# Expert weights cast to bf16 in memory during attention: the second layer too, in smaller pieces

## Chip, cores and metric

One Trainium2 chip, 8 cores, one program on all of them. The time is in device microseconds (us) of the slowest core. Cores 0 to 3 are die 0, cores 4 to 7 die 1. Each core has engines of its own: TensorE (PE), VectorE (DVE), ScalarE (ACT), GpSimd (POOL), SyncE (SP), and 16 DMA engines.

## What is computed

The input x is (2, 8192, 1024) in f32. After a layer norm, an attention and a mixture of experts both read the normalised x, and both are added to x:

```
xn = layernorm(x)
x + attention(xn, w_qkv, w_o) + ffn(xn)

attention: 16 heads of 64, causal, scores / sqrt(1024), softmax, values, @ w_o
ffn:       xr = xn * rsqrt(mean(xn^2) + 1e-6) * rms_w
           scores = softmax(xr @ gate_w.T)           # 8 experts, top 1
           e = argmax, s = max
           y = silu(xr @ W1[e] + b1[e]) @ W2[e] + b2[e]
           result y * s
```

W1 is (8, 1024, 4096) and W2 (8, 4096, 1024), both f32: 134 MB each.

## The kernel before, in words

**Work of a core.** A core owns 2048 tokens of one batch element, 16 chunks of 128. Four cores share a batch element; each computes the keys and values of all its 8192 tokens itself. Nothing passes between the cores.

**Attention stage (block `att`).** Heads go in 8 pairs. A pair has 140 score units: a unit is a set of key blocks against 512 queries or fewer (L510 scores, L633 exp, L529 values). `Plan` writes the order out by hand as 1130 slots; slot 4 + u holds score unit u and the values of unit u - 3, and each engine walks through the same slots in order. The projections K, Q and V of pair p (L555, L559, L563) are spread over the units of pair p - 1. They read normalised x of 16 groups of 512 tokens. Groups are stored to `xnt_sp` in memory once and reread by SP for each pair from 1 on (L475: 1 MB each, 96 of them, three buffers; a reread is put in the slot in which the last use of its buffer ends, some 18 slots before its own use). Between slots 138 and 440 the router runs (loads of x at L482, stores of its bf16 form at L486), and 23 zero fills of `xsort_sp` (L459). Then the tokens are sorted by expert: SP loads chunk ch (`xload`, L495, slots 445 to 505, every fourth slot), and POOL scatters it to its rows (`scatter`, L413, slots 450 to 510). Four buffers are used in turn, so `xload` of chunk ch waits for the scatter of chunk ch - 4.

**Casts.** W1 is needed in bf16. POOL starts DMAs from memory to memory that read f32 and write bf16 to `w1qb` (L398). W1 lies as 4096 rows of 8192 elements, one row being a partition's share of a quarter of an expert's W1. A cast takes 128 whole rows: 4 MB read, 2 MB written, 32 casts in all. They are spread evenly from slot 64 to slot 954 (`CAST_FROM`, L163 to L165). A cast waits for the values of its slot (`s_pv`), and for the cast two before it. POOL's other work in this stage stands in the same queue: the loads of the projection weights of pairs 2 to 7 (L407, slots 81, 85, 284, 424, 564, 704; they are cast on the way; pair p needs them when pair p - 1's units begin, slot 4 + 140 (p - 1)) and the scatters.

**First gathers.** After the last slot POOL waits until all casts have landed (L423), and until seven pairs of scores and values and their projections are done, and all scatters. Then it gathers the first expert's W1 (four quarters, L430) and the first two quarters of W2 (L436), while pair 7 still runs.

**Expert stage (block `moe`).** 23 blocks of 128 sorted rows run one after the other; the core's 2048 tokens need 16 full blocks and up to seven more where experts don't fill theirs, and spare ones at the end. A block belongs to one expert. Each quarter q of an expert's W1 is one gather of 128 rows of 16 KB (bf16, from `w1qb`, L970), each quarter of W2 two gathers of 128 rows of 16 KB (f32, from the input `w2q`, cast to bf16 as they land in SBUF, L977). If a block has the same expert as the one before, its row numbers are out of bounds and nothing is moved. Each quarter has one buffer. A quarter's gather for block b waits until block b - 1 has used that buffer (`s_h` for W1, `s_w2d` for W2). The tile `pool` holds W1 and W2's quarters 0 and 1, `mw` those of W2's quarters 2 and 3. `mw` lies in attention's SBUF space and can only be filled when attention has ended. TensorE's order in a block: W1 quarter 0, transposes of the next block's x (L1032), W1 quarter 1, W2 quarter 0, W1 quarter 2, W2 quarter 1, W1 quarter 3, W2 quarters 2 and 3 (L1000 for W1, L1020 for W2). VectorE then copies the result out (L1113), and SP stores it.

**Tail.** 16 chunks: attention's output by `w_o` (L1055), plus the gathered expert rows times their score (L1120), plus x (L1128), stored to `out`.

Of the kernel before, what the change touches and what calls it, by code (L numbers as in the profile page):

```python
# [9 lines left out]
BF16 = mybir.dt.bfloat16  # L10
# [7 lines left out]
FF, NE = 4096, 8  # L18
# [17 lines left out]
ROUTE_STEPS = 13  # L36
NXA = 32
NQ1 = 4
NCAST = NQ1 * NE
CAST_FROM = 60  # L40


# [29 lines left out]
class Plan:  # L72


    def __init__(self):
# [87 lines left out]
        s0, s1 = u0 + CAST_FROM, u0 + per * (NPAIR - 1) - 30  # L163
        for ci in range(NCAST):
            self.slots[s0 + ci * (s1 - s0) // NCAST].items.append(("cast", ci))  # L165

# [67 lines left out]
def _build():  # L234
    nc = bass.Bass("TRN2", target_bir_lowering=False)
    DT = nc.dram_tensor
# [7 lines left out]
    w1q = DT("w1q", [NE * 4 * 128, 8 * 1024], F32, kind="ExternalInput").ap()  # L244
    w2q = DT("w2q", [NE * 4 * 256, 4 * 1024], F32, kind="ExternalInput").ap()
# [10 lines left out]
    ysort_sp = DT("ysort_sp", [NSLOT, D], F32, kind="Internal").ap()  # L256
    attnx_sp = DT("attnx_sp", [TOWN, D], F32, kind="Internal").ap()
    w1qb = DT("w1qb", [NE * 4 * 128, 8 * 1024], BF16, kind="Internal").ap()

    P = Plan()  # L260
    U = P.units
# [30 lines left out]
    W2S = [pool[:, (4 + q) * 8192:(5 + q) * 8192] for q in range(2)]  # L292
    YSV = [pool[:, 49152 + i * 2 * D:49152 + (i + 1) * 2 * D].bitcast(F32) for i in range(2)]

    sem = nc.alloc_semaphore
    s_gw1 = [sem(f"s_gw1_{q}") for q in range(4)]
    s_gw2 = [[sem(f"s_gw2_{q}_{h}") for h in range(2)] for q in range(4)]
    s_xsc = [sem(f"s_xscatter{i}") for i in range(4)]
    s_cast = [sem(f"s_weight_cast{i}") for i in range(2)]

    with ExitStack() as actx:
        Ea = actx.enter_context
# [86 lines left out]
        with nc.Block("att") as blk:  # L389
            @blk.gpsimd  # L390
            def _(g_):
                w = Waits(g_)

                def cast(ci):
                    if ci >= 2:
                        w.wait_ge(s_cast[ci % 2], 16 * (ci // 2))
                    r = (ci // NQ1 * 4 + ci % NQ1) * 128
                    g_.dma_start(w1qb[r:r + 128, :], w1q[r:r + 128, :]).then_inc(s_cast[ci % 2], 16)  # L398

                for p in range(2):  # L400
                    g_.dma_start(WP[p], wp[p * 128:(p + 1) * 128, :]).then_inc(s_w[p], 16)
                for si, sl in enumerate(P.slots):
                    for it in sl.items:
                        if it[0] == "wload":
                            p = it[1]
                            w.wait_ge(s_pj, P.fin[("V", p - 2, NG - 1)] + 1)
                            g_.dma_start(WP[p % 2], wp[p * 128:(p + 1) * 128, :]).then_inc(s_w[p % 2], 16)  # L407
                        elif it[0] == "scatter":
                            ch = it[1]
                            w.wait_ge(s_slot, 1)  # L410
                            w.wait_ge(s_zf, 16 * NB)
                            w.wait_ge(s_xch[ch % 4], 16 * (ch // 4 + 1))
                            g_.indirect_dma_start(  # L413
                                xsort_sp[:, :], IndirectOffsetOnAxis(slot_i[:, ch:ch + 1], 0),
                                XSB[ch % 4], None).then_inc(s_xsc[ch % 4], 16)
                        elif it[0] == "cast":
                            w.wait_ge(s_pv, sl.pv)
                            cast(it[1])

                last_row = g_.to_reg(NE * 512 - 1)  # L420
                u7 = P.per * (NPAIR - 1)
                for i in range(2):
                    w.wait_ge(s_cast[i], 16 * (NCAST // 2))  # L423
                w.wait_ge(s_qk, u7)
                w.wait_ge(s_pv, u7)
                w.wait_ge(s_pj, P.fin[P.use_last[NG * (NPAIR - 1) - 1]] + 1)
                for i in range(4):
                    w.wait_ge(s_xsc[i], 16 * (NCH // 4))
                for q in range(4):
                    g_.indirect_dma_start(W1S[q], None, w1qb[:, :],  # L430
                                          IndirectOffsetOnAxis(wi32[:, q * NB:q * NB + 1], 0),
                                          bounds_check=last_row, oob_is_err=False).then_inc(s_gw1[q], 16)
                last_half = g_.to_reg(NE * 1024 - 1)
                for q in range(2):
                    for h in range(2):
                        g_.indirect_dma_start(W2S[q][:, h * 4096:(h + 1) * 4096], None, w2q[:, :],  # L436
                                              IndirectOffsetOnAxis(wh32[h][:, q * NB:q * NB + 1], 0),
                                              bounds_check=last_half, oob_is_err=False).then_inc(s_gw2[q][h], 16)

# [457 lines left out]
    with ExitStack() as mctx:  # L897
        Em = mctx.enter_context
        w1s = W1S
        w2s = W2S + [Em(nc.sbuf_tensor(f"mw2{i}", [128, 8 * 1024], BF16))[:] for i in range(2, 4)]  # L900
# [18 lines left out]
        with nc.Block("moe") as blk:  # L919
# [32 lines left out]
            @blk.gpsimd  # L952
            def _(g_):
                last_row = g_.to_reg(NE * 512 - 1)
                last_half = g_.to_reg(NE * 1024 - 1)
                for b in range(NB):
                    if b == NB - 3:
                        g_.dma_start(wob[:], w_o_in).then_inc(s_wol, 16)
                    if b >= 2:
                        g_.wait_ge(s_silu, 32 * (b - 1))  # L960
                    g_.indirect_dma_start(b1blk[b % 2][:], None, b1r[:, :],
                                          IndirectOffsetOnAxis(b1i32[:, b:b + 1], 0)).then_inc(s_gb1[b % 2], 16)
                    for kind, q in ((1, 0), (1, 1), (2, 0), (1, 2), (2, 1), (1, 3), (2, 2), (2, 3)):
                        if b == 0 and (kind == 1 or q < 2):
                            continue
                        at = IndirectOffsetOnAxis(wi32[:, q * NB + b:q * NB + b + 1], 0)
                        if kind == 1:
                            if b >= 1:
                                g_.wait_ge(s_h, 32 * (b - 1) + 8 * (q + 1))
                            g_.indirect_dma_start(w1s[q], None, w1qb[:, :], at, bounds_check=last_row,  # L970
                                                  oob_is_err=False).then_inc(s_gw1[q], 16)
                        else:
                            for h in range(2):
                                if b >= 1:
                                    g_.wait_ge(s_w2d, 8 * (b - 1) + 2 * q + h + 1)
                                at = IndirectOffsetOnAxis(wh32[h][:, q * NB + b:q * NB + b + 1], 0)
                                g_.indirect_dma_start(w2s[q][:, h * 4096:(h + 1) * 4096], None, w2q[:, :], at,  # L977
                                                      bounds_check=last_half,
                                                      oob_is_err=False).then_inc(s_gw2[q][h], 16)
                g_.wait_ge(s_h, 32 * NB)  # L980
                for i in range(2):
                    g_.wait_ge(s_yst[i], 16 * ((NB + 1 - i) // 2))
                for tc in range(NCH):
                    if tc >= 4:
                        g_.wait_ge(s_yx, tc - 3)
                    g_.indirect_dma_start(YG[tc % 4], None, ysort_sp[:, :],
                                          IndirectOffsetOnAxis(slot_i[:, tc:tc + 1], 0)).then_inc(s_yg[tc % 4], 16)
# [214 lines left out]
```

## Time and profile before

| | us |
|---|---|
| median of 3 runs | 2616.9 |
| lowest and highest | 2608.64, 2640.58 |
| the profiled execution | 2640.58 |
| its span (core 3, the slowest) | 2640.1 |
| spans of cores 0 to 7 | 2626.0, 2622.0, 2615.8, 2640.1, 2565.3, 2598.9, 2587.5, 2604.9 |

The span runs from the first to the last instruction of a core. A time such as 1528 is counted from the span's start. In the page's bars the span is cut in 40 slices of 66 us, and a digit is the busy share in tenths. The GB/s of a DMA view count the bytes that land: for a DMA that casts f32 to bf16 the bytes read are twice that. The DMA share is the busy share of the core's 16 DMA engines.

### The profile page before, as it was taken

What the parts mean: (1) busy time and instruction counts of PE and PEld (TensorE: products, weight loads), DVE (VectorE), ACT (ScalarE), POOL (GpSimd) and SP (SyncE); (2) the same over time, 40 slices, a digit from 0 to 9 for tenths busy, and PEclk for the clock granted to TensorE, in tenths of its full rate; (3) what the DMA queues carried; (4) which work ended last, traced back from release to release, by engine and by line L of the source; (5) the groups of instructions that cost most, each with busy time, mean ns of one, the idle gap of its engine ahead of it and who ended that gap; (6) DMA issues with size and microseconds to landing.
All of it is one profiled execution on the core that took longest, in us unless ns stands there. A gap on an engine that the chain in (4) does not pass through costs nothing. (4 is left out here: it accounts for less than half of the span.)

```text
span 2640.1 us, 66976 instructions; the slowest of 8 cores (2565.3 to 2640.1 us)
## 1 busy us (share of the span) xinstructions
PE 2208.5 (84%) x26536; PEld 1466.2 (56%) x26536; DVE 700.9 (27%) x1795; ACT 1460.0 (55%) x1989; POOL 348.5 (13%) x376
## 2 busy tenths in 40 slices
PE   3768888788888978999999978797788787779997
PEld 2555645555555555566666644574465455446763
DVE  3446515345444223224232220200000000000006
ACT  3456787565666767788888889432232222223320
POOL 0000000000000110000000010242233233223421
PEclk9889999998999989999999989898888898889998
DMA  6544697878666897778767470358994988991229
GB/s 175 163 165 161 149 177 144 178 196 185 145 173 161 194 201 146 163 167 197 175 162 177 114 192 2 87 148 214 203 241 108 219 220 194 206 219 33 67 55 344
DMA packets 95956, 436.88 MB, mean 165 GB/s; under 512 B 34592, under 2 KB 35344, under 8 KB 66856
## 3 DMA queue, kind: packets, MB, share of 16 engines
q0 software_dynamic: 47920, 222.79, 42.8%
q1 hardware_dynamic: 47736, 209.80, 25.0%
q8 instruction: 223, 3.65, 0.6%
q14 instruction: 77, 0.63, 0.1%
HBM read 900.91 MB, written 118.75 MB: 386 GB/s over the span
## 5 line engine op out<-in xcount | busy, mean ns | idle before, releaser
L633 ACT ACTIVATE apt<-pss 128x1024 bf16<-128x1024 f32 (+1 forms) x1120 | 1096.1, 1009 | 359.9 <-PE pss L510 301.7
L1071 ACT ACTIVATE mhs<-mph,mb 128x128 bf16<-128x128 f32 x736 | 251.2, 367 | 626.1 <-PE mph L1000 600.6
L1000 PE MATMUL mph<-mxt,pool 128*128 128x128 bf16 x5888 | 370.3, 226 | 32.1 <-DMA pool<-w1qb,mwi 21.5
L1000 PEld LDWEIGHTS mph<-mxt,pool 128*128 128x128 bf16 x5888 | 358.4, 102 | 58.3 <-issue 45.7
L563 PE MATMUL psj<-pool 128*128 128x128 bf16 x4096 | 315.6, 226 | 53.5 <-ACT pool L654 23.8
L555 PE MATMUL psj<-pool 128*128 128x512 bf16 x1024 | 306.2, 399 | 36.9 <-ACT pool L654 10.2
L563 PEld LDWEIGHTS psj<-pool 128*128 128x128 bf16 x4096 | 243.4, 101 | 141.1 <-issue 140.2
L529 PE MATMUL pso<-avp,apt 128*128 128x65 bf16 x4352 | 234.0, 196 | 32.5 <-issue 22.7
L529 PEld LDWEIGHTS pso<-avp,apt 128*128 128x128 bf16 x4352 | 193.7, 99 | 108.7 <-issue 70.8
L510 PE MATMUL pss<-aqt,akt 64*128 64x512 bf16 (+3 forms) x1280 | 221.9, 362 | 33.2 <-ACT apt L633 31.3
L529 PE MATMUL pso<-pool,apt 128*128 128x65 bf16 x4352 | 230.6, 195 | 18.4 <-issue 16.0
L1020 PE MATMUL mpy<-mw,mhs 128*128 128x512 bf16 x736 | 190.6, 418 | 64.8 <-DMA mw<-w2q,mwh 64.8
L529 PEld LDWEIGHTS pso<-pool,apt 128*128 128x128 bf16 x4352 | 195.3, 99 | 86.4 <-issue 40.6
L510 PE MATMUL pss<-pool 64*128 64x512 bf16 (+3 forms) x1280 | 220.1, 360 | 12.6 <-ACT apt L633 9.1
L730 DVE TENSOR_TENSOR apt<-apt,acap 128x128 bf16<-128x128 bf16 (+2 forms) x704 | 147.7, 251 | 308.1 <-ACT apt L633 303.2
L1113 DVE COPY pool<-mpy 128x1024 f32<-128x1024 f32 x23 | 28.2, 1225 | 753.8 <-PE mpy L1020 753.8
L1020 PE MATMUL mpy<-pool,mhs 128*128 128x512 bf16 x736 | 181.5, 401 | 39.7 <-DMA pool<-w2q,mwh 39.7
L398 POOL DMA_DIRECT2D w1qb<-w1q x32 | 16.8, 525 | 1213.5 <-PE pso L529 1213.5
L1020 PEld LDWEIGHTS mpy<-mw,mhs 128*128 128x128 bf16 x736 | 74.1, 104 | 168.8 <-issue 102.1
L555 PEld LDWEIGHTS psj<-pool 128*128 128x128 bf16 x1024 | 69.2, 99 | 158.0 <-issue 135.2
L1020 PEld LDWEIGHTS mpy<-pool,mhs 128*128 128x128 bf16 x736 | 71.1, 101 | 136.4 <-issue 68.1
L970 POOL DMA_INDIRECT pool<-w1qb,mwi x88 | 87.3, 992 | 271.2 <-PE mph L1000 270.9
(125 smaller groups left out, 1521.8 us busy)
## 6 DMA issues: line engine op xcount, KB each, us to landing
pool<-xnt_sp SPq DMA_DIRECT2D x96, 1024.0 KB, 7.9
w1qb<-w1q POOLq DMA_DIRECT2D x32, 2048.0 KB, 18.8
pool<-x_str SPq DMA_DIRECT2D x96, 512.0 KB, 4.6
xnt_sp<-pool SPq DMA_DIRECT2D x16, 1024.0 KB, 6.6
ysort_sp<-pool SPq DMA_DIRECT2D x23, 512.0 KB
out<-pool SPq DMA_DIRECT2D x16, 512.0 KB
pool<-wp POOLq DMA_DIRECT2D x8, 768.0 KB, 14.0
xsort_sp<-OT SPq DMA_DIRECT2D x23, 256.0 KB, 13.0
```

The source lines that it names most:

```text
L398: g_.dma_start(w1qb[r:r + 128, :], w1q[r:r + 128, :]).then_inc(s_cast[ci % 2], 16)
L510: ins = t.matmul(ps_s[u % 2][:, h * 512 + i * x.w:h * 512 + (i + 1) * x.w], KT[x.p % 2][h * 64:(h + 1) * 64, kb * 128:(kb + 1) * 128], QT[ ...
L529: ins = t.matmul(ps_o[h][:, c * 65:(c + 1) * 65], PT[u % NPT][:, a:a + 128], VPv[x.p % 2][:, kb, h, 0:65], start=(x.first and c == 0), sto ...
L555: ins = t.matmul(ps[:], wv[:, cd, 128:256], xt[:, cd, :], start=(cd == 0), stop=(cd == 7))
L563: ins = t.matmul(ps[:, a * 128:(a + 1) * 128], xt[:, cd, a * 128:(a + 1) * 128], wv[:, cd, 256:384], start=(cd == 0), stop=(cd == 7))
L633: s.activation(PT[u % NPT][:].rearrange("p (h q) -> p h q", h=2)[:, :, 0:n], ps_s[u % 2][:].rearrange("p (h q) -> p h q", h=2)[:, :, 0:n], ...
L730: ins = v.tensor_tensor(pt[:, h], pt[:, h], cp, ALU.min)
L970: g_.indirect_dma_start(w1s[q], None, w1qb[:, :], at, bounds_check=last_row, oob_is_err=False).then_inc(s_gw1[q], 16)
L1000: ins = t.matmul(ps_h[nh % 4][:, 0:128], w1s[q][:, dc * 1024 + ffc * 128:dc * 1024 + ffc * 128 + 128], xsT[b % 2][:, dc * 128:(dc + 1) * 128],
L1020: ins = t.matmul(ps_y[:, dn * 512:(dn + 1) * 512], hsl[q][:, ffc * 128:(ffc + 1) * 128], w2s[q][:, ffc * 1024 + dn * 512:ffc * 1024 + (dn ...
L1071: s.activation(hsl[q][:, ffc * 128:(ffc + 1) * 128], ps_h[nh % 4][:, 0:128], AF.Silu, bias=b1blk[b % 2][:, q * 8 + ffc:q * 8 + ffc + 1]).t ...
L1113: v.tensor_copy(ysv[b % 2], ps_y[:]).then_inc(s_yev, 1)
```

## The change

The number of casts goes from 32 to 256. The first 128 make `w1qb`, the other 128 a new tensor `w2qb` with W2 in bf16. A cast takes 128 rows by 2048 columns, which is 8 KB of each row read and 4 KB written (1 MB read, 0.5 MB written in all). Four may be under way instead of two. They are spread over the same slots. Both gathers of W2 read `w2qb`; their rows of 4096 elements are then 8 KB. The wait ahead of the first gathers covers all 256.

```diff
-NCAST = NQ1 * NE
+NCAST = 8 * NQ1 * NE
...
+    w2qb = DT("w2qb", [NE * 4 * 256, 4 * 1024], BF16, kind="Internal").ap()
...
-    s_cast = [sem(f"s_weight_cast{i}") for i in range(2)]
+    s_cast = [sem(f"s_weight_cast{i}") for i in range(4)]
...
                 def cast(ci):
-                    if ci >= 2:
-                        w.wait_ge(s_cast[ci % 2], 16 * (ci // 2))
-                    r = (ci // NQ1 * 4 + ci % NQ1) * 128
-                    g_.dma_start(w1qb[r:r + 128, :], w1q[r:r + 128, :]).then_inc(s_cast[ci % 2], 16)
+                    if ci >= 4:
+                        w.wait_ge(s_cast[ci % 4], 16 * (ci // 4))
+                    if ci < NCAST // 2:
+                        dst, src, r, c = w1qb, w1q, ci // 4 * 128, ci % 4 * 2048
+                    else:
+                        k = ci - NCAST // 2
+                        dst, src, r, c = w2qb, w2q, k // 2 * 128, k % 2 * 2048
+                    g_.dma_start(dst[r:r + 128, c:c + 2048], src[r:r + 128, c:c + 2048]
+                                 ).then_inc(s_cast[ci % 4], 16)
...
-                for i in range(2):
-                    w.wait_ge(s_cast[i], 16 * (NCAST // 2))
+                for i in range(4):
+                    w.wait_ge(s_cast[i], 16 * (NCAST // 4))
...
-                        g_.indirect_dma_start(W2S[q][:, h * 4096:(h + 1) * 4096], None, w2q[:, :],
+                        g_.indirect_dma_start(W2S[q][:, h * 4096:(h + 1) * 4096], None, w2qb[:, :],
...
-                                g_.indirect_dma_start(w2s[q][:, h * 4096:(h + 1) * 4096], None, w2q[:, :], at,
+                                g_.indirect_dma_start(w2s[q][:, h * 4096:(h + 1) * 4096], None, w2qb[:, :], at,
```

## Rows read from the trace of the kernel before

**Rows 1.** The page: busy time, bars in 40 slices, shares of the chain.

```profile
PE 2208.5 (84%) x26536; PEld 1466.2 (56%) x26536; DVE 700.9 (27%) x1795; ACT 1460.0 (55%) x1989; POOL 348.5 (13%) x376
...
PE   3768888788888978999999978797788787779997
...
DMA  6544697878666897778767470358994988991229
...
DMA mw<-w2q,mwh 13%; PE mph L1000 9%; PE mpy L1020 8%; DMA out<-pool 1%; DMA pool<-x_str 1%; DMA mxr<-xsort_sp 1%; POOL mw L977 0%; DMA pool<-ysort_sp,msloti 0%; PE mpy L1013 0%; PE mpw L1032 0%; DVE pool L1120 0%; POOL pool L970 0%; DVE pool L1128 0%; ACT mhs L1071 0%
```

**Rows 2.** Chain in order of time, core 3: start us, us, what.

```profile
1668.77 3.73 DMA mxr<-xsort_sp
...
1856.26 47.96 DMA mw<-w2q,mwh
```

**Rows 3.** Timeline, VectorE, core 3, copies at L1113: start us, us, what, idle before.

```profile
1711.89 1.22 DVE L1113 COPY pool<-mpy 128x1024 f32<-128x1024 f32 x1 [25.68 <-PE mpy L1020]
1741.63 1.22 DVE L1113 COPY pool<-mpy 128x1024 f32<-128x1024 f32 x1 [24.23 <-PE mpy L1020]
1771.72 1.23 DVE L1113 COPY pool<-mpy 128x1024 f32<-128x1024 f32 x1 [24.60 <-PE mpy L1020]
1827.57 1.22 DVE L1113 COPY pool<-mpy 128x1024 f32<-128x1024 f32 x1 [50.44 <-PE mpy L1020]
...
2560.85 1.23 DVE L1113 COPY pool<-mpy 128x1024 f32<-128x1024 f32 x1 [27.52 <-PE mpy L1020]
```

**Rows 4.** Windows, cores 3 and 2: busy by engine, PEclk, DMA share, GB/s.

```profile
312.00:1480.00 1168.00, 1040.96 (x14196) 682.75 (x14195) 407.76 (x1142) 874.28 (x887) 35.61 (x54) 0.96 0.77 173
...
312.00:1480.00 1168.00, 1033.95 (x14339) 693.35 (x14440) 411.31 (x1148) 889.87 (x901) 35.74 (x54) 0.96 0.78 174
```

**Rows 5.** Windows, core 1: alone, then beside core 0.

```profile
1500.00:1504.00 4.00, 4.00 (x44) 2.22 (x42) 1.55 (x6) 3.86 (x5) 0.00 (x0) 0.50 1.03 442
...
1508.00:1528.00 20.00, 16.25 (x231) 9.46 (x230) 4.34 (x22) 19.95 (x24) 0.00 (x0) 1.00 1.01 166
```

**Rows 6.** Windows, core 0: beside core 1, then alone.

```profile
1508.00:1528.00 20.00, 13.85 (x147) 7.65 (x144) 3.81 (x13) 13.65 (x15) 2.17 (x3) 0.58 1.00 325
...
1532.00:1548.00 16.00, 12.87 (x186) 7.62 (x186) 6.30 (x27) 15.61 (x19) 0.00 (x0) 1.00 1.03 215
```

**Rows 7.** Windows while both cast: core 2, then core 3.

```profile
417.00:425.00 8.00, 7.96 (x118) 5.35 (x114) 3.63 (x13) 6.55 (x7) 0.00 (x0) 1.00 0.93 111
...
417.00:425.00 8.00, 7.96 (x116) 5.35 (x114) 3.63 (x12) 6.73 (x7) 0.00 (x0) 1.00 0.97 112
```

**Rows 8.** The page: DMA issues, KB each, median us to landing.

```profile
pool<-xnt_sp SPq DMA_DIRECT2D x96, 1024.0 KB, 7.9
w1qb<-w1q POOLq DMA_DIRECT2D x32, 2048.0 KB, 18.8
...
pool<-wp POOLq DMA_DIRECT2D x8, 768.0 KB, 14.0
```

**Rows 9.** Timeline, POOL, core 3: first cast, two late ones, first gather.

```profile
312.16 0.53 POOL L398 DMA_DIRECT2D w1qb<-w1q  x1 [309.29 <-PE pso L529]
...
1361.68 0.50 POOL L398 DMA_DIRECT2D w1qb<-w1q  x1 [30.33 <-PE pso L529]
...
1459.42 0.50 POOL L398 DMA_DIRECT2D w1qb<-w1q  x1 [30.60 <-PE pso L529]
1528.24 1.06 POOL L430 DMA_INDIRECT pool<-w1qb,mwi  x1 [68.32 <-PE pss L510]
```

**Rows 10.** Timeline, PE, core 3: a stop inside a group.

```profile
470.26 0.57 PE L529 MATMUL pso<-avp,apt 128*128 128x65 bf16 x7 [5.46 <-issue]
```

**Rows 11.** Waits, core 3, 312 to 1480 us: total, times, longest.

```profile
POOL xsort_sp L413 <- DMA pool<-xs_sp: 106.3, 11, 38.3
...
PE pso L529 <- issue: 38.7, 18, 5.5
...
PE psj L555 <- DMA pool<-xnt_sp: 6.2, 1, 6.2
```

## The prediction

> **What bounds the kernel now.** I read the page's busy bars first. TensorE is busy for 84% of the span, and in slices 28 to 36 its bar stands at 7 or 8 while the DMA bar, but for one slice, stands at 8 or 9. The chain that ended last agrees: 13% of the span is DMA of `mw<-w2q`, more than either group of matmuls has in it [rows 1]. So I went to the chain in order of time: inside one expert block stands a wait of 47.96 us for a gather of W2 [rows 2]. The VectorE copies at L1113 close each of the 23 blocks and give a clock for the stage. Blocks that keep their expert end 29.74 us apart (1711.89 to 1741.63); one that loads a new expert takes 55.85 us (1771.72 to 1827.57) [rows 3]. From the end of block 0 to that of block 22 pass 848.96 us; 22 blocks of 29.74 would be 654.3, so 194.7 us are waiting, in seven changes of expert. That is what the change can win.
>
> The attention stage before it looks bound by TensorE and ScalarE: from 312 to 1480 us the DMA share of core 3 is 0.77, so the queues seem to have a quarter to spare [rows 4]. But a share of engine time is not the memory's load, and here the prediction is decided. So I looked at cores 0 and 1 while they gather their first expert. Core 1 alone lands 442 GB/s in bf16 (1500 to 1504 us). From 1508 to 1528 core 0 is also gathering, in bf16 at 325, and core 1 has gone on to f32 rows landing at 166, which is 332 GB/s read: together 657. When core 1 is done, core 0's f32 gather lands at 215, or 430 read [rows 5, 6]. All at a DMA share of about 1. One core can draw 430 to 442 GB/s, but the pair shares some 657. Casts obey the same limit: cores 2 and 3 both cast around 417 to 425 us, landing 111 and 112 GB/s [rows 7]. Each byte landed by a cast is two read and one written, so that is 3 x 223 = 669. I take 663 GB/s a pair, reads and writes added.
>
> The Trainium skill ("HBM Reference", Specifications (TRN2)) says instead that two cores share about 716 GB/s. The rows above show 657 and 669 in this kernel. By 716 the casts below would end at 312 + 1085.6 MB / 716 GB/s = 1828 us and the kernel would gain and lose about the same; by the rows it loses. The rows decide.
>
> **The change, part by part.**
>
> *Gathers of W2 in bf16.* A change of expert moves 8.4 MB of W1 (bf16) and reads 16.8 MB of W2 (f32): 25.2 MB. At a core's half of the pair's rate, 332 GB/s, that is 75.8 us. The stall shown is 55.85 - 29.74 = 26.1, so about 49.7 us of load are hidden behind the blocks. With w2qb it is 16.8 MB: 50.6 us, so about 1 us remains. I allow 2 us for each of seven: 14 instead of 194.7, a gain of 180.7 us. At least 170 (3.5 us each), at most all 194.7. That a gather is priced by what it reads is in the same rows: with the partner active, 325 landed in bf16 against 166 from f32 [rows 5, 6]. POOL issues as many gathers as before.
>
> *The casts' traffic.* From 312 to 1480 us cores 3 and 2 land 173 and 174 GB/s, so 202.6 MB each in 1168 us [rows 4]. All 32 casts of 2 MB lie in this stretch [rows 8, 9]: 67.1 MB landed, but 201.3 MB of memory traffic, so 134.2 to add; the six weight loads of 768 KB in this stretch [rows 8] are cast too and add 4.7. That makes 341.5 MB a core, 585 GB/s a pair, 88% of 663. The memory is nearly full, although the engines' share is 0.77. W2's casts add the same 201.3 MB: 542.8 MB a core, 1085.6 a pair. At 663 GB/s this takes 1637 us. The first cast still goes out at 312 us (slot 64) [rows 9], so the last one lands at about 1949 us. The schedule wants it before 1480, and the expert stage began at 1668.77 [rows 2].
>
> *What waits for it.* POOL waits for all four cast semaphores before the first gather of W1 (issued at 1528 now [rows 9]); behind that wait stand the first expert's gathers and POOL's whole expert stage. So TensorE's expert stage can't start before 1949. Of the present lead, 141 us from 1528 to 1669, nothing is left: block 0 loads at memory speed, 2 us to issue, 50.6 for its 16.8 MB, 3.6 for the last sixteen matmuls. It ends at 2005 instead of 1711.9: +293 us.
>
> *Attention in between.* Casts are issued in order on POOL, 256 pieces over the same 890 slots, and from the first on they fall behind. Queued behind them on POOL are the scatters (slots 450 to 510) and the weight loads of pairs 4 to 7. The reload of sorted x on SP (`xload`) waits for a scatter four chunks back, and SP's rereads of x stand behind it. A reread is due some 18 slots after its issue and lands in 7.9 us [rows 8], so SP holds TensorE up there when POOL is late. The last weight load (slot 704) stands behind 184 of the 256 pieces, so it goes out near 312 + 0.72 x 1637 = 1490; pair 7 needs it in slot 844, which is at about 1364 now (the cast of slot 842 goes out at 1361.68 [rows 9]). The 304 us from there to the end of attention put that end at 1800 to 1860: later than now, but still under 1949, so this delay costs nothing by itself.
>
> *The pieces.* A cast is now 128 rows of 8 KB read and 4 KB written, with four in flight (6.3 MB of traffic, about 19 us at 332 GB/s), enough to keep the memory busy. Before, TensorE stops in the middle of one group of matmuls with no operand missing, 5.46 us at 470 us [rows 10]; over the casts' stretch such stops at L529 are 38.7 us in 18 waits, and one reread is 6.2 us late [rows 11]. I read them as program text and small loads queued behind a cast's large packets; smaller pieces may shorten them. What that could give is between nothing and some 60 us of attention, and the end of attention is off the path now. I cost it at 0. The 224 further issues of 0.5 us on POOL are hidden: POOL is 13% busy [rows 1].
>
> **Sum.** The profiled execution took 2640.6 us (span 2640.1). +293 for the start and end of block 0, -181 for the stalls: +112, 2753 us. The tail (79 us behind the last block) stays. This execution is 24 us above the median of 2616.9. If memory sets the end, what makes one execution's attention longer is swallowed, which would favour a few us less: I forecast 2750.
>
> **Rivals.**
> - *The memory gives more than the rows show.* Smaller, strided pieces may do better than contiguous 4 MB ones. At 712 GB/s a pair the casts end at 1837, and gain and loss cancel: 2640. From 737 on it would be faster by 2%. To hide all, with the casts done by 1616, it would take 833 and give 2460. Against it: all the rows with both cores at full share, read-only and mixed, lie at 657 to 669. For it: a single cast stretch supports the mixed figure, and part of the demand may lie before or after my window. The no-change case 0.12, faster 0.07. The figure of the Trainium skill (above) would be this rival.
> - *The queues lock.* At the scatters POOL waits for SP's reload and SP for POOL's scatter. POOL already waits 106.3 us there in 11 waits [rows 11]. If cast issue stops in them while the partner isn't using the memory, up to 80 us of memory time is lost, and smaller packets may lose some per cent more. Then 2830. Chance 0.13.
> - *A gather is priced by what it lands.* Then bf16 saves nothing and only the casts' cost remains: 2640 + 293 = 2930. Rows 5 and 6 speak against it: 0.01.
>
> **How the numbers follow.** The forecast, memory-bound casts at 640 to 690 GB/s a pair, has 0.67. At 690 they end at 1885, giving 2685; at 640 at 2008, giving 2810. With the lock above and the rival at 712 below, eight in ten lie in 2640 to 2835. Slower by over 2% (about what a measurement of this kernel can tell from no change), that is over 2669: 0.67 + 0.13 + 0.01 = 0.81. Within 2%: 0.12. Faster: 0.07.
>
> **What would show it.** Right: the windows of the attention stage show DMA share near 1 without a break from 312 us to about 1950; POOL's casts wait for earlier casts, the last issued near 1930; the first gather of W1 is released by a cast; TensorE is idle for tens of us before block 0, which takes over 50 us; later blocks with a new expert end 30 to 33 us apart. Wrong: the last cast lands before 1650, or the two cores of a pair together move clearly over 700 GB/s while casting; or changes of expert still cost over 10 us each, which would void the gain.

## The result, and the profile after

The changed kernel takes 2831.4 us, median of four runs (2821.2 to 2833.0), against 2617.6 for the kernel before: a ratio of 1.078, with a 95% interval of 1.071 to 1.085. It is slower by 7.8%. The profiled execution is set by core 3 again, with a span of 2831.4 us. In some executions of any of these kernels the cores of one die show a lower granted clock and the time is some per cent longer; ratios and intervals here are formed without them, the medians with them.

The page of the kernel after, against [rows 1, 8]: busy time of TensorE, its bar and that of DMA in 40 slices of 71 us, the chain's shares, and DMA issues with the median us to landing.

```profile
PE 2203.0 (78%) x26536; PEld 1468.9 (52%) x26536; DVE 701.3 (25%) x1795; ACT 1459.2 (52%) x1989; POOL 465.5 (16%) x600
...
PE   3778977555877873799999699871299999999996
...
DMA  6545799999999999999999999999738848882219
...
PE mph L1006 12%; PE mpy L1026 11%; DMA mw<-w2qb,mwh 1%; DMA out<-pool 1%; DMA pool<-x_str 1%; DMA mxr<-xsort_sp 0%; PE mpy L1019 0%; PE mpw L1038 0%; ACT mhs L1077 0%; DMA pool<-ysort_sp,msloti 0%; DVE pool L1126 0%; DVE pool L1134 0%; POOL mw L983 0%; DMA ysort_sp<-pool 0%; DVE pool L1119 0%
...
pool<-xnt_sp SPq DMA_DIRECT2D x96, 1024.0 KB, 15.4
w1qb<-w1q POOLq DMA_DIRECT2D x128, 512.0 KB, 25.6
w2qb<-w2q POOLq DMA_DIRECT2D x128, 512.0 KB, 25.6
```

The chain says where the gain is: W2's gathers had 13% of the span and now have 1%, and from slice 30 on TensorE's bar stands at 9. The DMA bar says where the loss is: a row of 9s from slice 6, where the casts have just begun, to slice 28 (1982 us), and only then does the expert stage begin. A reread of x lands in 15.4 us, where it took 7.9.

Windows, core 3, against [rows 4]: us, busy time of PE, PEld, DVE, ACT and POOL, then PEclk, DMA share, GB/s landed.

```profile
312.00:1480.00 1168.00, 871.25 (x11440) 564.11 (x11436) 347.66 (x955) 698.33 (x711) 108.14 (x192) 0.88 1.00 171
1480.00:1900.00 420.00, 352.45 (x4645) 220.93 (x4641) 97.33 (x319) 326.69 (x337) 36.94 (x72) 0.91 1.00 150
1900.00:1980.00 80.00, 21.65 (x290) 12.73 (x288) 6.33 (x27) 23.89 (x27) 7.43 (x15) 0.64 0.96 110
1980.00:2030.00 50.00, 0.00 (x0) 0.00 (x0) 0.00 (x0) 0.00 (x0) 10.50 (x11) 0.50 0.75 253
```

The DMA share is 1.00 where it was 0.77, and yet the bytes landed fell from 173 to 171 GB/s: more of them are a cast's, which cost three bytes of traffic for one landed. TensorE did 871 us of work in the 1168 where it had done 1041, and its granted clock fell from 0.96 to 0.88. So attention itself became longer: its last matmul stands at 1929 us, where it stood at 1666.

Timeline, POOL, core 3, against [rows 9]: last cast, first and last of the eight first gathers, and the first instruction of the expert stage.

```profile
1967.39 0.52 POOL L403 DMA_DIRECT2D w2qb<-w2q  x1 [4.94 <-DMA w2qb<-w2q]
1981.74 1.04 POOL L436 DMA_INDIRECT pool<-w1qb,mwi  x1 [13.84 <-issue]
...
1990.88 0.99 POOL L442 DMA_INDIRECT pool<-w2qb,mwh  x1 [0.27 <-issue]
2026.98 0.97 POOL L967 DMA_INDIRECT mb<-b1r,mb1i  x1 [35.10 <-POOLq L390]
```

The last casts are released by casts. The last of all lands 12.8 us after its issue, at 1980.2, and the first gather goes out behind it, 454 us later than before. Then nothing but the gathers moves until 2027: TensorE, VectorE and ScalarE have zeros in the window 1980 to 2030 above.

Timeline, VectorE, core 3, against [rows 3]: the copies that close blocks 0, 1 and 22.

```profile
2070.00 1.22 DVE L1119 COPY pool<-mpy 128x1024 f32<-128x1024 f32 x1 [25.53 <-PE mpy L1026]
2100.52 1.23 DVE L1119 COPY pool<-mpy 128x1024 f32<-128x1024 f32 x1 [24.86 <-PE mpy L1026]
...
2750.11 1.23 DVE L1119 COPY pool<-mpy 128x1024 f32<-128x1024 f32 x1 [27.52 <-PE mpy L1026]
```

Block 0 ends 358.1 us later than before, and the 22 blocks behind it take 680.1 us instead of 848.96: a gain of 168.9. The slowest block takes 34.3 us. The tail is 81 us (79 before). 358 - 169 + 2 = 191, which is the difference of the two profiled spans (2831.4 - 2640.1). The other seven cores show the same: first gathers at 1977 to 1986, block 0 ending at 2062 to 2073.

### The profile page after: what moved, and what is told of

Read it like the earlier page. It is cut to its first block and busy times, and to the rows that moved or that the text cites. A ratio compares the mean times of both kernels' runs of the same rounds, so it can differ in the third digit from the quotient of the medians.

```text
span 2831.4 us, 67648 instructions; the slowest of 8 cores (2800.9 to 2831.4 us)
## 1 busy us (share of the span) xinstructions
PE 2203.0 (78%) x26536; PEld 1468.9 (52%) x26536; DVE 701.3 (25%) x1795; ACT 1459.2 (52%) x1989; POOL 465.5 (16%) x600
## 5 line engine op out<-in xcount | busy, mean ns | idle before, releaser
L561 PE MATMUL psj<-pool 128*128 128x512 bf16 x1024 | 327.9, 422 | 189.7 <-DMA pool<-xnt_sp 128.0
L1006 PE MATMUL mph<-mxt,pool 128*128 128x128 bf16 x5888 | 355.2, 221 | 25.0 <-ACT mhs L1077 23.7
L1006 PEld LDWEIGHTS mph<-mxt,pool 128*128 128x128 bf16 x5888 | 341.7, 99 | 46.6 <-issue 29.9
L569 PEld LDWEIGHTS psj<-pool 128*128 128x128 bf16 x4096 | 249.7, 102 | 149.8 <-issue 148.9
L535 PE MATMUL pso<-avp,apt 128*128 128x65 bf16 x4352 | 245.1, 200 | 43.7 <-DVE apt L736 22.7
L535 PEld LDWEIGHTS pso<-avp,apt 128*128 128x128 bf16 x4352 | 203.8, 102 | 137.2 <-issue 107.1
L561 PEld LDWEIGHTS psj<-pool 128*128 128x128 bf16 x1024 | 71.2, 101 | 317.9 <-issue 297.5
L403 POOL DMA_DIRECT2D w1qb<-w1q x128 | 66.9, 523 | 1009.1 <-PE pso L535 622.3
L403 POOL DMA_DIRECT2D w2qb<-w2q x128 | 66.1, 516 | 719.7 <-DMA w2qb<-w2q 415.6
L1026 PE MATMUL mpy<-pool,mhs 128*128 128x512 bf16 x736 | 168.0, 382 | 0.0
L1026 PE MATMUL mpy<-mw,mhs 128*128 128x512 bf16 x736 | 162.9, 379 | 0.8 <-DMA mw<-w2qb,mwh 0.7
## 6 DMA issues: line engine op xcount, KB each, us to landing
pool<-xnt_sp SPq DMA_DIRECT2D x96, 1024.0 KB, 15.4
```

The costliest lines, as they stand in the source:

```text
L403: g_.dma_start(dst[r:r + 128, c:c + 2048], src[r:r + 128, c:c + 2048]).then_inc(s_cast[ci % 4], 16)
L535: ins = t.matmul(ps_o[h][:, c * 65:(c + 1) * 65], PT[u % NPT][:, a:a + 128], VPv[x.p % 2][:, kb, h, 0:65], start=(x.first and c == 0), sto ...
L561: ins = t.matmul(ps[:], wv[:, cd, 128:256], xt[:, cd, :], start=(cd == 0), stop=(cd == 7))
L569: ins = t.matmul(ps[:, a * 128:(a + 1) * 128], xt[:, cd, a * 128:(a + 1) * 128], wv[:, cd, 256:384], start=(cd == 0), stop=(cd == 7))
L1006: ins = t.matmul(ps_h[nh % 4][:, 0:128], w1s[q][:, dc * 1024 + ffc * 128:dc * 1024 + ffc * 128 + 128], xsT[b % 2][:, dc * 128:(dc + 1) * 128],
L1026: ins = t.matmul(ps_y[:, dn * 512:(dn + 1) * 512], hsl[q][:, ffc * 128:(ffc + 1) * 128], w2s[q][:, ffc * 1024 + dn * 512:ffc * 1024 + (dn ...
```

## The experiments

All of them are edits of the changed kernel, and stage figures are those of core 3. The kernel before ran beside each, and the ratios are to it; they ran on three chips, so between experiments the ratios are the safer comparison. Lines left out of a diff are marked by dots. The theory: a pair of cores shares one memory rate, the casts of W2 use it up, and the expert stage waits for them. The first three kernels take the change apart.

**W1 alone, in the small pieces.**

```diff
-NCAST = 8 * NQ1 * NE
+NCAST = 4 * NQ1 * NE
...
-  if ci < NCAST // 2:
+  if True:
       dst, src, r, c = w1qb, w1q, ci // 4 * 128, ci % 4 * 2048
...
-  g_.indirect_dma_start(w2s[q][...], None, w2qb[:, :], at,
+  g_.indirect_dma_start(w2s[q][...], None, w2q[:, :], at,
```

> W1 alone is cast, in the change's small pieces with four under way; W2 is gathered in f32 from the input as before. Theory (the pair's memory is full: the bytes of W2's casts set the cost): the traffic is that of before, so the last cast lands before about 1500 us, the first block of experts ends near 1700, and the time is that of before within 1.5% (2580 to 2640). Rival (small pieces are slow, or four under way starve the rereads): a good part of the loss of 214 us is here already, over 2680 us. Beside that: if stops of TensorE without a missing operand come from large cast packets, the 38.7 us of them at the values line shrink and the time is up to 40 us under that of before.

Measured: 2593.1 us, a ratio to before of 0.988 (0.980 to 0.996). The last cast goes out at 1428.6, the first gather at 1472.9, block 0 ends at 1657.0, and the 22 blocks take 839.4 us. On the page of this kernel, a reread and a cast land so:

```profile
pool<-xnt_sp SPq DMA_DIRECT2D x96, 1024.0 KB, 8.5
w1qb<-w1q POOLq DMA_DIRECT2D x128, 512.0 KB, 8.6
```

So neither the 8 KB pieces nor the issues on POOL cost anything: this kernel is a little faster than the one before. On core 3 the expert stage began at 1611 instead of 1668, as attention ended 57 us earlier. But core 3 was the latest of the cores before; by the medians of the eight cores the stage begins at 1602 instead of 1644, 42 us earlier. The stops of TensorE at the values line fell from 38.7 us in 18 waits [rows 11] to 19.0 us in 18, the longest from 5.5 to 2.2 us. The kernel differs from before in two things, smaller pieces and four under way instead of two; which of them helps was not told apart. The loss sits with W2's casts.

**Both casts, in the old large pieces.**

```diff
-NCAST = 8 * NQ1 * NE
+NCAST = 2 * NQ1 * NE
...
-  w.wait_ge(s_cast[ci % 4], 16 * (ci // 4))
+  w.wait_ge(s_cast[ci % 2], 16 * (ci // 2))
...
-  dst, src, r, c = w1qb, w1q, ci // 4 * 128, ci % 4 * 2048
+  dst, src, r, n = w1qb, w1q, ci * 128, 128
...
-  dst, src, r, c = w2qb, w2q, k // 2 * 128, k % 2 * 2048
+  dst, src, r, n = w2qb, w2q, k * 256, 256
-  g_.dma_start(dst[r:r + 128, c:c + 2048], src[r:r + 128, c:c + 2048]
-               ).then_inc(s_cast[ci % 4], 16)
+  g_.dma_start(dst[r:r + n, :], src[r:r + n, :]
+               ).then_inc(s_cast[ci % 2], 16)
```

> W1 and W2 are both cast and gathered in bf16 as in the change, but in pieces of 4 MB read with two under way, as before had them for W1. Theory (bytes): the last cast lands within 40 us of the change's 1981, and the time is within 2% of its 2831. Rival (small pieces or their number cost): the last cast lands over 60 us earlier and the time is under 2770.

Measured: 2945.0 us, 1.122 (1.109 to 1.136). The last cast lands at 1968, within the 40 us that the theory gave it, but the time is 4% above 2831 and not within 2%; the rival missed on both. The same bytes in large pieces are 114 us worse than in small ones. The page of this kernel, then its waits (total, times, longest) and POOL's timeline:

```profile
pool<-xnt_sp SPq DMA_DIRECT2D x96, 1024.0 KB, 28.6
```

```profile
POOL w2qb L403 <- PE pso L535: 729.3, 30, 46.5
...
PE psj L561 <- DMA pool<-xnt_sp: 288.2, 28, 34.9
```

```profile
1952.32 0.50 POOL L403 DMA_DIRECT2D w2qb<-w2q  x1 [21.16 <-PE pso L535]
2006.19 1.06 POOL L436 DMA_INDIRECT pool<-w1qb,mwi  x1 [53.37 <-PE pss L516]
```

Here it is not the casts that are late: their releaser is TensorE's own slot. The rereads are, each 28.6 us, due after some 18 slots, and TensorE loses 288.2 us to them in 28 waits (in the changed kernel 128.0 in 16). Attention ends only at 2145. The bytes under way at a time are about the same in both kernels: here a cast of 6.3 MB of traffic is issued every 26 us and takes 26 to land, in the changed kernel four of 1.6 MB are under way. So with the memory near full (a DMA share of 0.95 from 312 to 1980 us) the form of the pieces decides who is starved. Whether it is their size or the length of their rows (32 KB read of W1 and 16 KB of W2, against 8 KB) was not told apart.

**No casts of W2, and its gathers in bf16 all the same.** This tells what the gather's side alone is worth. The kernel leaves out W2: it gathers rows of `w1qb` in its place, as many bytes of them, so its second layer has another result.

```diff
-NCAST = 8 * NQ1 * NE
+NCAST = 4 * NQ1 * NE
...
-  if ci < NCAST // 2:
+  if True:
...
+    w2v = w1qb.rearrange("r (h c) -> (r h) c", h=2)
...
-  g_.indirect_dma_start(w2s[q][...], None, w2qb[:, :], at,
+  g_.indirect_dma_start(w2s[q][...], None, w2v[:, :], at,
```

> As e1, but W2's gathers read bf16 rows of 8 KB from w1qb, so W2's casts are left out and the result of the second layer is another one; its time has the gain of the bf16 gathers without the price of their casts. Theory (a gather is priced by what it reads from memory): each change of expert costs 0 to 4 us over a plain block instead of 28, the stage shrinks by 170 to 190 us, and the time is 2420 to 2470. Rival (priced by what it lands): no gain against e1, about 2600.

Measured: 2417.0 us, 0.918 (0.909 to 0.927), 3 us under the range expected. Against W1 alone that is 176 us less; the 22 blocks take 668.8 instead of 839.4. Two blocks of this kernel, the second with a new expert:

```profile
1694.07 1.22 DVE L1117 COPY pool<-mpy 128x1024 f32<-128x1024 f32 x1 [24.30 <-PE mpy L1024]
1726.66 1.23 DVE L1117 COPY pool<-mpy 128x1024 f32<-128x1024 f32 x1 [27.19 <-PE mpy L1024]
```

32.6 us, where the same change of expert cost 55.85 before and 58.1 with W1 alone. The casts of W2 then cost 2831 - 2417 = 414 us for a gain of 176.

**The end of the stage.** Block 0 took 88 us from the first gather where I had expected 56. The theory: the block `att` ends only when POOL's gathers have landed. So the gathers go into the expert stage instead, behind a wait for the casts.

```diff
-  for i in range(4):
-      w.wait_ge(s_cast[i], 16 * (NCAST // 4))
...
-  for q in range(4):
-      g_.indirect_dma_start(W1S[q], None, w1qb[:, :], ...)
...
+  for i in range(4):
+      g_.wait_ge(s_cast[i], 16 * (NCAST // 4))
+  for q in range(4):
+      g_.indirect_dma_start(w1s[q], None, w1qb[:, :], ...)
```

> The change, with the first gathers issued at the start of the expert stage instead of at the end of the attention stage on POOL. In the change 35 us pass between POOL's last first-gather and its first instruction of the expert stage, and x of block 0 is loaded only then. Theory (the end of a stage waits until the DMAs that POOL issued in it have landed): without them the expert stage begins right behind the last cast, x is loaded beside the gathers, block 0 ends 25 to 45 us earlier (near 2035 instead of 2070), and the time is about 2795. Rival (the gathers themselves are late and nothing but memory speed holds block 0): no difference, 2831 within 10 us.

Measured: 2834.8 us, 1.078 (1.067 to 1.088): no gain. The theory holds for its step: SP begins the stage at 1979.8, before the first gather (1980.95). It holds for the casts too: TensorE has finished attention at 1922, POOL's last cast lands at 1974.7, and only then does the stage begin, though the wait for the casts stands inside it now. Block 0 ends at 2054 instead of 2070, and that is still 73 us behind the first gather, with a new wait on TensorE:

```profile
2025.02 3.23 PE L998 MATMUL mph<-mxt,pool 128*128 128x128 bf16 x32 [30.15 <-ACT mhs L1069]
```

and behind it, in the waits of the same kernel, ScalarE waits for its bias:

```profile
ACT L1069 <- DMA mb<-b1r,mb1i: 104.3, 1, 104.3
```

The small gather of b1 now stands on POOL's queue behind eight weight gathers.

**The bias first.**

```diff
+  g_.indirect_dma_start(b1blk[0][:], None, b1r[:, :],
+                        IndirectOffsetOnAxis(b1i32[:, 0:1], 0)).then_inc(s_gb1[0], 16)
   for q in range(4):
       g_.indirect_dma_start(w1s[q], None, w1qb[:, :], ...)
```

> e4 (first gathers issued in the expert stage) with the gather of block 0's bias ahead of them on POOL, not behind eight gathers of weights. In e4 ScalarE waits for that bias and TensorE stands 30 us in block 0 for ScalarE. Theory: that wait goes, TensorE then waits for each quarter of the weights as it lands, block 0 ends 55 to 62 us after the first gather's issue (88 in the change, 73 in e4), and the time is 15 to 30 us under the change's, 2800 to 2815. Rival (block 0 is held by memory speed alone): as e4.

Timeline, POOL:

```profile
1986.97 1.01 POOL L945 DMA_INDIRECT mb<-b1r,mb1i  x1 [20.11 <-issue]
1988.25 1.06 POOL L948 DMA_INDIRECT pool<-w1qb,mwi  x1 [0.27 <-issue]
```

Block 0 ends at 2046.1, 57.9 us behind the first gather, as the prediction's 56 had it. Measured: 2822.3 us, 1.079 (1.071 to 1.087), above the total expected. The 30 us are seen in the stage; in the time of the slowest core the kernel can't be told from the changed one. That core is now core 5: its block 0 ends at 2045.5 instead of 2068.4, but its 22 blocks take 694.7 us instead of 667.7. What makes them longer is open.

**Half of W2.** If bytes decide, quarters 0 and 1 alone should bring the stage's start back with them, at half of the gain.

```diff
-NCAST = 8 * NQ1 * NE
+NCAST = 6 * NQ1 * NE
...
...
+  src, last = w2q, last_half
+  if q < 2:
+      at = IndirectOffsetOnAxis(wi32[:, (q + 2 * h) * NB + b:...], 0)
+      src, last = w2qb, last_row
```

> Half of W2 (quarters 0 and 1 of each expert) is cast and gathered in bf16, the other half gathered in f32; pieces as in the change. Theory (bytes over a full memory): 442 MB a core from 312 us at 325 GB/s lands the last cast near 1670 us instead of 1981; block 0 then ends near 1750, a change of expert costs 13 to 17 us over a plain block, and the time is 2580 to 2640, level with before. Rival (the loss goes in proportion to the casts): half way between e1 and the change, about 2710.

Measured: 2647.4 us, 1.010 (1.005 to 1.014), somewhat above what was expected. The first gather is issued at 1679.5, where the bytes put it (about 1670), but attention ends at 1745 and holds the stage up; with W1 alone it ended at 1611. A change of expert takes 40 to 47 us, and the 22 blocks 748.6. So 100 MB a core of additional traffic made attention itself 134 us longer. TensorE's waits for rereads are only 30.9 us of that; its granted clock is 0.89 to 0.93 in stretches of 200 us between 500 and 1100 us, where W1 alone has 0.97 to 0.99. How the 134 us divide was not worked out.

**Half of W2, and casts from the start on.** Before slot 64 the memory has room (a DMA share of 0.52 up to 312 us with half of W2), so 32 pieces go there. Those of the first four slots wait for normalised x (`s_xn`).

```diff
+  NF = 32
+  for ci in range(NF):
+      self.slots[ci // 4 if ci < 16 else 4 + (ci - 16) * (s0 - 4) // (NF - 16)].items.append(("cast", ci))
+  for ci in range(NF, NCAST):
+      self.slots[s0 + (ci - NF) * (s1 - s0) // (NCAST - NF)].items.append(("cast", ci))
```

> As e5, with 32 of the 192 pieces moved ahead of slot 64, into the first 312 us, where the memory is about half loaded. Theory: about 50 MB of traffic a core leave the full stretch, the last cast lands 100 to 150 us earlier, before attention ends, and the time is 2500 to 2570, under before and under e1. Rival (the early casts delay the loads of x and the first groups by as much): no gain over e5.

Measured: 2616.3 us, 1.000 (0.997 to 1.004). The theory's 2500 to 2570 was missed. The rival's "no gain" was missed too: beside half of W2 without the early casts (1.010, 1.005 to 1.014) it is 1% better. Windows of this kernel and of the one with W1 alone, both 0 to 100 us, core 3:

```profile
0.00:100.00 100.00, 27.68 (x248) 19.81 (x248) 29.20 (x69) 26.98 (x32) 7.68 (x18) 0.86 0.93 179
```

```profile
0.00:100.00 100.00, 43.39 (x416) 32.62 (x416) 38.66 (x91) 37.04 (x43) 1.49 (x6) 0.94 0.61 173
```

The first gather moves to 1587.8, but the loads of x now wait behind casts (83.5 us of waits on VectorE up to 400 us), TensorE has done 16 us less work in the first 100, and attention ends at 1719, 26 us earlier than with half of W2 where the first gather is 92 us earlier. The room was not free.

**All of W2, from the start on**, with the same edit on the changed kernel.

> The change in full, with 32 of its 256 pieces moved into the first 312 us. Theory (all that counts is how many bytes the full stretch has to move): 50 MB a core at 325 GB/s are 155 us, so the last cast lands near 1830 instead of 1981 and the time is 2670 to 2710. Rival (the casts are held up by their order on POOL and by attention's own pace): the last cast moves by under 60 us and the time stays over 2770.

Measured: 2785.2 us, 1.062 (1.054 to 1.071), the time in the range of the rival. The first gather comes at 1880.6, 101 us earlier, between the theory's 150 and the rival's 60. Cores 0 to 3 have spans of 2701 to 2723, but cores 4 to 7 of 2746 to 2783; on core 7 the 22 blocks take 735.4 us (654.3 in the changed kernel). From 2000 to 2600 us its TensorE waits for ScalarE in small steps (43.0 us in 49 waits) and hardly for gathers, at a granted clock of 0.97 where core 3 has 1.00. Why only on that die is open.

**The middle way, twice.** Half of W2 and W1 alone, with 24 and 16 pieces between slots 10 and 63, past the loads at the start.

```diff
+  NF = 24
   for ci in range(NCAST):
-      self.slots[s0 + ci * (s1 - s0) // NCAST].items.append(("cast", ci))
+      at = 10 + ci * (s0 - 10) // NF if ci < NF else s0 + (ci - NF) * (s1 - s0) // (NCAST - NF)
+      self.slots[at].items.append(("cast", ci))
```

> As e5 (half of W2 cast), with 24 of the 192 pieces in slots 10 to 63, behind the first loads of x, where e6 had 32 from slot 0 on. In e6 the statistics of x waited 83 us for loads of x in the first 400 us, and the weight load of slot 81 went out 57 us later than before. Theory (that was the early casts' price, and pieces a little later don't pay it): the weight load of slot 81 goes out within 20 us of before's 340, the last cast lands near 1600, and the time is 2560 to 2605. Rival (any bytes added to attention cost it about what they save): 2605 to 2640, as e6.

> As e1 (W1 in small pieces, W2 in f32), with 16 of its 128 pieces in slots 10 to 63. Theory: the memory's load in the stretch behind slot 64 falls by 25 MB a core, attention ends 0 to 20 us earlier than e1's, and the time is 2575 to 2600. Rival (the early slots are as sensitive as the later ones): as e1 or up to 20 us slower.

Measured: half of W2 2631.1 us, 1.005 (1.000 to 1.010), with the first gather at 1606.2 and attention's end at 1733.7; W1 alone 2609.2 us, 0.988 (0.976 to 1.001). Neither beats its parent by more than the interval, and both times lie where the rival had them.

**W1 alone, again**, as the best version so far, on another chip and with more executions.

> e1 once more, beside e10 and e11 on one chip, to compare with them. 0.988 of before, as it was.

Measured: 2597.3 us, 0.991 (0.986 to 0.995). The version with only W1 cast, in small pieces, beats both kernels: by about 1% the one before, with the interval below 1 on both chips, and by some 8% the changed one.

## Why the prediction came out, step by step

The forecast was 2750 us, slower, with a range of 2640 to 2835. The time lies 81 us above it, at the upper end of the range. The profiled span lies 79 us above the sum's 2753: 33 + 32 + 12 = 77 us in three steps, and 2 in the tail.

- **The bytes and the memory's rate: mechanism right, rate 2% high.** First gather predicted at 1949, measured at 1981.7: 1085.6 MB in 1669.7 us are 650 GB/s a pair, not 663. (What landed in the stretch by the windows, with two bytes more for each byte of a cast, comes to 545 MB a core, against the 543 of the sum.) Half of W2 gives the same figure: 884.3 MB (442.1 a core) in 1679.5 - 312 us, 647 GB/s. This is +33 us. By the 716 GB/s of the Trainium skill ("HBM Reference", Specifications (TRN2)) the casts would have ended at 1828, an estimate; the 650 measured decides. That the pair shares the rate rests on [rows 5 to 7], and the casts of the kernel before bear it out. Of the casts of cores 2 and 3, the 30 that have a cast of the partner beside them for less than a quarter of their time land in 14.3 to 22.4 us, half of them within 16.6; the 18 that have one for three quarters or more take 18.7 to 28.9, with a median of 23.9. 6.3 MB in 14.3 us are 440 GB/s, which is what one core alone drew in [rows 5]. The cores' other traffic differs between those times too, so this is no clean pair of experiments, but a limit of each core's own at 325 GB/s is ruled out.
- **Block 0: the step that failed.** "2 us to issue, 50.6 for its 16.8 MB, 3.6 for the last sixteen matmuls" priced 56 us; it took 88.3. The sum overlapped the gathers with the start of the stage. Yet POOL's first instruction of the stage came 35.1 us late, and all else with it. Moving the gathers past the end of `att` let the stage start 47 us earlier; with the bias in front as well block 0 took 57.9. Before, the gathers were issued 140 us ahead of the stage, and this wait could not be seen. This is +32 us. The step's time was right; what had to happen before it was left out.
- **Changes of expert.** Right: between nothing and 4.5 us instead of 26.1 are left, in sum 15.7 us over seven blocks of 29.74 where 14 were allowed. The stage gained 168.9 us in the profiled executions where 180.7 were forecast (176 in the time between the two kernels that isolate it). The missing 12 us are mostly in the 15 blocks without a change, which the sum left at 29.74: they took 30.4 us on average (29.9 before). This is +12, and 1 us below the lower bound that I gave (170).
- **Attention's end: right mechanism, late by 69 us or more, without effect here.** I put it at 1800 to 1860; on core 3 the last matmul stands at 1929. The last weight load did set it, standing behind 185 casts as I had it behind 184. But I let the casts progress evenly from 312 on, and it went out at 1575 and not near 1490. TensorE stood for it, in the timelines of POOL and PE:

```profile
1575.19 0.56 POOL L413 DMA_DIRECT2D pool<-wp  x1
1606.55 1.87 PE L561 MATMUL psj<-pool 128*128 128x512 bf16 x4 [26.51 <-DMA pool<-wp]
```

The stretch behind it took 323 us and not 304, at a granted clock of 0.92. With half of W2 a miss at this place decided: there the casts are done at 1680 and attention only at 1745, with no wait for such a load. I treated attention as a bystander; its loads stand in the same queues as the casts, and so the half versions missed what I expected of them.
- **The pieces, costed at 0.** With W1 alone the pieces and the deeper queue gave 57 us of attention on core 3, 42 by the medians of the cores; the bound I gave was up to 60. With both casts they are worth 114 us against large ones. The runs agree with large packets as the cause of the stops inside a group, though what TensorE waits for in them is not shown: the longest is 5.5 us before, 6.2 with both casts in large pieces, 2.2 and 2.3 with small ones. In the changed kernel they became shorter but more (29, 31.2 us in sum), against [rows 11]. The sign of this step was right to leave open; the effect was larger than zero.
- **The lock of the queues.** A part of it is seen: reloads that wait for a scatter are 138.6 us on SP's queue in 11 waits. But the DMA share stays at 1.00, so no memory time was lost, and that rival did not happen, though its price (2830) is the time measured. The agreement of that number is chance; the 77 us are accounted for above.

## What to carry to other kernels

Work that is "hidden" behind a compute stage must be priced in bytes read plus bytes written against what the cores that share a memory can move together, not against the busy share of the DMA engines: a share of 0.77 was 88% of the 663 GB/s that the rows gave. Ask how many bytes a conversion in memory saves later for each byte it moves now: here 201 MB a core of extra traffic bought 176 us of stalls and cost 414, and the same idea at half size paid back nothing. If background copies must run, try small pieces, for the foreground's loads are queued among them (here small ones were better in both pairs of kernels), and let small loads go ahead of large ones on the same queue.

## What the runs showed of the hardware that was not expected

- The next block of code began only when the DMAs that POOL had issued in the last one had landed: 35.1 us behind the last gather here, with TensorE, VectorE and ScalarE idle. With the gathers moved out, the stage began 5 us after the last cast had landed (1974.7, 1979.8). Before, nothing was to be seen of it.
- A cast that reads 4 MB and writes 2 MB landed in 14.3 us at best (440 GB/s) while the other core of the pair had hardly a cast under way, and in 18.7 to 28.9 us beside one.
- A gather of a bias behind eight weight gathers on the same queue cost TensorE a wait of 30.15 us; with it in front, block 0 ended 57.9 us behind the first gather instead of 73.0.
- With the memory full, 1 MB rereads landed in 15.4 us among pieces of 8 KB rows and in 28.6 us among the large ones, at the same total of bytes; with W1 alone in small pieces in 8.5.
